# Wider channel products per mode, later weight loads and evenly queued block copies in a spectral kernel

### What is the reference?

```python
# layer 0: wavelet gate, 1x1 convolution, layer norm over channels, relu
u_k = x + up(g * u_LH) + up(g * u_HL)
y = einsum('bchw,oc->bohw', u_k, conv_w) + conv_b
t = relu(layernorm_over_channels(y) * ln_w + ln_b)

# layer 1: spectral convolution on the 20 x 20 lowest modes, then a blur
x_ht = dht_2d(t)
out_ht = zeros_like(t)
out_ht[:, :, :20, :20] = compl_mul2d(x_ht[:, :, :20, :20], w1)   # w1: (64, 64, 20, 20)
y = dht_2d(out_ht) / (H * W)
y = gaussian_smoothing_4d(y)          # over image, channel, h and w
return y * mask                       # abs(fftfreq(512)) <= 0.25
```

### What does the change do?

The matmul of a mode moves 64 columns of `pmix` where it moved two, and writes 64 columns of the bank; the next matmul writes over all but the first two. The columns beyond are those of the next modes, and `pmix` gets 31 modes of room behind its end. The loads of the mode weights 1, 2 and 3, of which the first stood among the last stores of the transform, all stand behind those stores and behind the load of the last 16 rows of `ft[3]`; this load moves from ScalarE's queue to SyncE's. Of the twelve block copies SyncE's queue issued eight and ScalarE's four; each now issues six.

```diff
+SPAN = 64
-        pmix = carve(400, 2)
+        pmix = carve(400 + SPAN // 2 - 1, 2)

-        def load_blocks(queue, parts):
+        def load_blocks(queue, parts, some=slice(0, 4)):
             for even, odd in parts:
-                for ga, gb, sh in ((0, 0, 0), (1, 1, 0), (1, 0, 1), (0, 1, 1)):
+                for ga, gb, sh in ((0, 0, 0), (1, 1, 0), (1, 0, 1), (0, 1, 1))[some]:
...
             load_spectrum(2)
-            sp_.wait_ge(spec, 1)
-            load_fifth(1)
             store_f(UNITS - LAG, 1)
...
             load_spectrum(3, 0, 112)
             store_f(UNITS - LAG + 1, 0)
             store_f(UNITS - LAG + 2, 1)
-            for v in (2, 3):
+            sp_.wait_ge(f_done, UNITS)
+            for s in range(2):
+                sp_.wait_ge(f_out[s], 32 * UNITS // 2)
+            load_spectrum(3, 112, 128)
+            for v in (1, 2, 3):
                 sp_.wait_ge(spec, v)
                 load_fifth(v)
...
-            load_blocks(sp_, ((0, HALF), (2 * HALF, 64 + HALF)))
+            load_blocks(sp_, ((0, HALF),))
+            load_blocks(sp_, ((2 * HALF, 64 + HALF),), slice(0, 2))
...
-            for s in range(2):
-                act.wait_ge(f_out[s], 32 * UNITS // 2)
-            act.dma_start(ft[3][112:128, :], f_dram[N - 16:N, :, :].rearrange("h k c -> h (k c)")).then_inc(ft_in[3], 16)
...
             load_blocks(act, ((64, 64 + 2 * HALF),))
+            load_blocks(act, ((2 * HALF, 64 + HALF),), slice(2, 4))
...
-                        last = pe.matmul(psum[64 * j:64 * j + 64, 2 + a // 8, at:at + 2], w_tiles[a // 2][:, i % FIFTH, :],
-                                         pmix[:, i, :], start=True, stop=True)
+                        last = pe.matmul(psum[64 * j:64 * j + 64, 2 + a // 8, at:at + SPAN], w_tiles[a // 2][:, i % FIFTH, :],
+                                         pmix[:, i:i + SPAN // 2, :].rearrange("p m b -> p (m b)"), start=True, stop=True)
```

More of the change, by code:

```diff
@@ L893, in _ @@
             for b, c in ((1, afar), (0, anear)):
-                dve.tensor_scalar(pmix[:, :, b], psum[:, 0, 0:400], c, None, ALU.mult).then_inc(pm, 1)
+                dve.tensor_scalar(pmix[:, 0:400, b], psum[:, 0, 0:400], c, None, ALU.mult).then_inc(pm, 1)
             dve.wait_ge(paired, 2)
@@ L897, in _ @@
             for b, c in ((0, afar), (1, anear)):
-                dve.scalar_tensor_tensor(pmix[:, :, b], psum[:, 1, 0:400], c, pmix[:, :, b], ALU.mult, ALU.add).then_inc(pm, 1)
+                dve.scalar_tensor_tensor(pmix[:, 0:400, b], psum[:, 1, 0:400], c, pmix[:, 0:400, b], ALU.mult, ALU.add).then_inc(pm, 1)
             dve.wait_ge(mode_done, 5)
```

### What did one profiled run look like?

The page is one execution under the profiler, slowest core; times in us unless marked ns, Lnnn a source line. Parts: engine busy times, 40 slices in busy tenths (PEclk is TensorE's granted clock), DMA queues, the critical chain, the costliest instruction groups (busy, mean ns, idle before and its releaser), DMA issues.

```text
span 2199.8 us, 105776 instructions
## 1 busy us (share of the span) xinstructions
PE 1908.7 (87%) x42144; PEld 1622.4 (74%) x42144; DVE 1816.3 (83%) x1991; ACT 1478.4 (67%) x2490; POOL 1216.5 (55%) x911
## 2 busy tenths in 40 slices
PE   7999999999999878888888888888888885857774
PEld 6999999999999866666666666666666663835543
DVE  4888888888888858999999999999999995048775
ACT  3666666666666557788888887888878874036554
POOL 1222222222222238999999999999999995013221
PEclk9999999999999989999999999999999998568777
DMA  4777788878778677776767767777677778359998
GB/s 128 228 236 234 233 237 237 237 236 235 235 235 237 177 264 262 236 243 229 237 232 243 238 229 237 237 239 234 233 238 242 229 278 290 108 133 300 287 286 266
DMA packets 321816, 515.59 MB, mean 234 GB/s; under 512 B 18810, under 2 KB 220538, under 8 KB 303866
## 3 DMA queue, kind: packets, MB, share of 16 engines
q1 hardware_dynamic: 284624, 478.15, 70.1%
q10 hardware_dynamic: 37146, 36.77, 5.0%
HBM read 333.01 MB, written 179.38 MB: 233 GB/s over the span
## 4 chain that ended last, share of the span: by engine, by line
PE 48%; issue 16%; DVE 11%; DMA 8%; ACT 7%; DVEq 5%; SPq 4%; ACTq 1%; POOL 1%; POOLq 0%
PE banks L986 19%; PE banks L1000 9%; PE banks L1041 6%; PE banks L1060 6%; DVEq L826 4%; DMA out<-arena 4%; DVE arena L826 4%; PE banks L1080 4%; DVE banks L826 3%; ACT arena L666 3%; ACT rmix L640 3%; DMA arena<-x 2%; PE banks L1149 2%; SPq L471 2%; DVE arena L795 1%
## 5 line engine op out<-in xcount | busy, mean ns | idle before, releaser
L514 POOL TENSOR_TENSOR arena<-arena 128x1024 f32<-128x1024 f32 x254 | 484.1, 1906 | 84.8 <-DVE arena L858 84.8
L517 POOL TENSOR_TENSOR arena<-arena 128x1024 f32<-128x1024 f32 x254 | 494.6, 1947 | 19.9
L986 PE MATMUL banks<-arena 128*64 128x134 f32 (+1 forms) x8192 | 491.2, 277 | 8.6 <-ACT arena L593 6.2
L500 POOL TENSOR_TENSOR arena<-arena 128x518 f32<-128x518 f32 x128 | 165.4, 1292 | 559.7 <-DVE arena L795 559.7
L986 PEld LDWEIGHTS banks<-arena 128*64 128x64 f32 x8192 | 463.9, 136 | 10.0 <-issue 9.6
L795 DVE RECIPROCAL arena<-arena 128x518 f32<-128x518 f32 (+1 forms) x136 | 448.2, 3296 | 4.7
L826 DVE SCALAR_TENSOR_TENSOR banks<-arena,banks 128x512 f32<-128x512 f32 x512 | 360.2, 748 | 88.2 <-PE banks L1080 87.6
L593 ACT ACTIVATE arena<-banks 128x512 f32<-128x512 f32 x512 | 265.0, 602 | 211.0 <-PE banks L986 203.2
L1041 PE MATMUL banks<-rmix,arena 128*128 128x256 f32 x1048 | 264.2, 395 | 118.8 <-ACT rmix L640 116.7
L826 DVE SCALAR_TENSOR_TENSOR arena<-arena,banks 128x512 f32<-128x512 f32 x512 | 346.4, 718 | 0.0
L672 ACT ACTIVATE arena<-arena 128x1024 f32<-128x1024 f32 x256 | 269.1, 1051 | 93.2 <-DVE arena L826 93.0
(11 more groups left out here) (84 smaller groups left out, 1967.1 us busy)
## 6 DMA issues: line engine op xcount, KB each, us to landing
arena<-x SPq DMA_DIRECT2D x256, 1024.0 KB, 6.0
out<-arena SPq DMA_DIRECT2D x128, 510.0 KB
out<-arena SPq DMA_DIRECT2D x128, 385.5 KB, 3.5
low_scratch<-arena ACTq DMA_DIRECT2D x128, 259.0 KB, 3.1
arena<-low_scratch SPq DMA_DIRECT2D x127, 259.0 KB, 3.7
out<-arena SPq DMA_DIRECT2D x128, 129.0 KB, 7.3
arena<-w_modes SPq DMA_DIRECT2D x5, 2560.0 KB, 16.4
f_scratch<-arena SPq DMA_DIRECT2D x256, 40.0 KB
```

The costliest lines, as they stand in the source:

```text
L514: pool.tensor_tensor(v, v, spread(rstd[s][:, 16 * g:16 * g + 16], [(1, 16), (0, C)]), ALU.mult).then_inc(vn_done, 1)
L517: pool.tensor_tensor(by_channel, by_channel, spread(lnq, [(2, C // 2), (0, 16), (1, 2)]), ALU.add).then_inc(vb_done, 1)
L986: last = pe.matmul(o[64 * e:64 * e + 64, :, 64 * m:64 * m + w], xs[s][:, m, at:at + 64], dwt_h[:, m, :, 0:w], start=(m == 0), stop=(m == C ...
```

### What were the times without the change?

| what | value |
|---|---|
| median of three runs | 2198.79 us |
| the profiled execution's own time | 2201.55 us |
| its span in the profile | 2199.8 us |
| TensorE (PE) busy | 1908.7 us (87%) |
| VectorE (DVE) busy | 1816.3 us (83%) |
| ScalarE (ACT) busy | 1478.4 us (67%) |
| GpSimd (POOL) busy | 1216.5 us (55%) |
| moved by DMA | 515.59 MB, 234 GB/s over the span |
| mean granted TensorE clock | 0.942 |
| channel products (L1149) on the chain of waits | from 1883.31 us on |
| first block copy (L360) issued | 1930.9 us |

### Did it help?

Run time went down by 1.0%.

The changed kernel takes 2178.75 us, the median of four runs (2174.96 to 2182.78), beside 2200.41 us for the kernel before (four runs, 2198.17 to 2205.70). The ratio is 0.9896 with a 95% interval of 0.9873 to 0.9919: 21.7 us, or 1.0%, faster. The profiled execution took 2178.82 us, with a span of 2177.0 us.

A forecast was written before the change was run, and what follows sets the result against it. The prediction took the serial chain of waits between the transform and the final synthesis to bound the kernel: 2198.8 - 12 (queue) - 14 (products) - 1 (block copies) = 2171.8 us, predicted as 2172 us, range 2163 to 2187.

The forecast's parts named there:

- The queue: Between transform and products: without weight loads ahead, the last stores take 14 us together and the load 3.5; 12 us saved.
- The granted clock in the products: Channel products: with 64 columns the engine looks busy and keeps its clock, where it had 0.50; 14 us saved.
- The 32 ns taken from a neighbouring form: Channel products: time per instruction taken from the first stage's 67-column matmuls, 262.4/8192, at clock 0.9 or more.
- The size of that term: Channel products: 41.52 us for 800 instructions become 25.6 us, 27 with some wait for weights; 14 us saved.
- the predicted wait for weights: Channel products: they barely wait for the later-started weight fifths, which takes them from 25.6 to 27 us.
- The block copies: Copies after the products: 1 us saved; four of 16 engines carry two rows each, however the copies are queued.
- The final synthesis only shifts: End of the kernel: the final synthesis follows its stores and only shifts; no saving counted.
- The strongest way to the other side: Products: clock stays at half, 51 us, and weights delay them or the queue gains only 5; 2203 us; chance slower 0.04.

### Why was the prediction right, and where it was off?

The change was predicted to save 27 us and to end at 2172 us; it saved 21.7 us and ended at 2178.75 us. Of the 7 us between the two times 1.6 are the kernel before, whose median rose from 2198.79 to 2200.41 us with one more run; in the rest the terms missed mostly in one direction, so the hit owes little to errors that cancel. The measured gain has two causes of nearly equal size in the full change, 10.7 us in the channel products and 11.3 us in the queue ahead of them, and each is shown by a run that has it alone. With only the 64 moving columns the kernel took 2180.01 us beside 2200.68 us, since the channel products (400 small matmuls, 800 instructions in the trace) fell from 41.5 to 23.6 us; with only the weight loads moved behind the transform's last stores and its last 16 rows it took 2187.32 us, since the last rows landed 11 us earlier. Together they gave less than the sum, because the earlier products run under the weight transfers and took 30.8 us.

- **The queue, 12 us predicted: right, 11.3 us measured.** The forecast was that the transform's last stores and its last load stood behind weight loads of 2.56 MB in the same transfer engines, and that they would take 14 and 3.5 us without them. With those gone, one store of 3.94 us and a load of 4.82 us took the place of 13.13, 7.61 and 8.88 us on the chain. The load of 320 KB took 1.3 us more than guessed; up to the end of the stores 7.3 us were won where the guess had 6.7. What the move of this load to SyncE's queue did by itself is not shown.
- **The granted clock in the products: the mechanism was right.** The forecast was that matmuls with 64 moving columns would keep the clock that those with two lose. With two the clock fell from 1.00 to 0.50 some 1.7 us after their start and stayed there for the other 39.8 us. With 64 it stayed at 1.00 for all 23.6 us where nothing interrupted. The columns cost nothing visible at either level of the clock: an instruction takes 29.5 ns at 1.00 against about 53 ns at 0.50. The 32 ns taken from a neighbouring form were a little too much.
- **The size of that term, "25.6 us, with some wait for weights 27, 14 saved": mis-sized, 10.7 us measured.** This is the term that was off. The products took 30.8 us, not 27. Undisturbed they take 23.6 us; 3.8 us went into two gaps, and about 3 us into two stretches at half clock, at the start (226 instructions took 8.23 us in place of 6.86) and after the second gap (445 took 14.79 us; 13.24 where the clock stayed up). The half clock at the start is not in every execution: two kernels with the same products and the same loads, which differ only in the block copies behind them, started at 1.00 and took 28.8 and 30.0 us, with gaps of 1.9 and 2.5 us. The gaps were not the predicted wait for weights: with all weights' traffic left, but only eight modes of each fifth read, they stayed at the same instructions (1.98 and 0.97 us), and with the traffic taken away they vanished (23.55 us). They are 256 instructions apart, and in all eight gaps of four traces the gap ended 2.3 to 2.6 us after a packet of instructions, however long it was: TensorE waited for its own code, which came late behind the weight traffic. No term of the forecast had a price for code.
- **What the forecast left out beside this.** The last rows' matmuls, 3.74 us before, took 4.54 us, and the fold of each mode with its negative, between them and the products, ran at clock 0.50 instead of 1.00: 1.5 us lost. The blur behind the products ran at 1.00 instead of 0.50: 1.3 us won.
- **The block copies, 1 us predicted: none measured.** They took 21.6 us with eight and four, with six and six, and with all twelve on one queue. The forecast's reason, that four of sixteen engines carried two rows each, was wrong twice. The share of 0.62 fits four engines with two rows and twelve with one, and it fits ten with two and six with none just as well; the small packets, 120 for 12 copies where copies of 16 rows have 192, speak for ten. And with sixteen rows, one for each engine, the copies took 21.6 us all the same. The rate was 6.1 to 6.4 GB/s for each row moved, with ten engines or sixteen.
- **"The final synthesis only shifts": right**, 247.4 us in both traces.

The strongest way to the other side was a clock that stays at half in spite of the columns. In the full change it was there for only 3 us at the start and for 3 us after the second gap.

### What carries over to other kernels?

Where a run of narrow matmuls is long enough for the granted clock to fall, look at the count of instructions in windows at either clock: if columns are free at that rate, moving more of them than are needed can keep the clock; here one changed size gave 18 us. Before moving a bulk load to overlap a stretch of unrolled code, ask what else comes through the same transfer engines, code included: two good changes that meet in one stretch can lose more than a quarter of their sum, here 8.5 of 30.3 us. The faster the engine runs through its code, the sooner it meets this: at half clock the same transfers caused no gap. And before spreading copies over queues, find what their rate goes with: rows, engines or queues.

### What did the runs show of the hardware?

- A 128x64 weight load with a matmul of 2 or of 64 moving fp32 columns took the same time: the first 1.5 us at clock 1.00 count 52 and 50 instructions, and half a microsecond at 0.50 counts 14 and 14 to 16. One takes 29.5 ns at 1.00 and 53 ns at 0.50.
- 800 such instructions with 2 columns, without a gap between them, lost the full clock 1.7 us after their start and had 0.50 for the other 39.8 us; with 64 columns they had 1.00 for all 23.6 us.
- TensorE stalled for 1.0 to 2.5 us at points 128 matmuls (256 instructions with the weight loads) apart while transfers ran at 320 to 450 GB/s and the products at clock 1.00. It did not stall without the transfers (23.55 us for 800), nor under them at clock 0.50 (41.05 us). Each stall ended 2.3 to 2.6 us after an instruction packet of about 16 KB, and these packets came 6.2 to 7.7 us apart under the transfers and 3.2 to 4 without.
- SBUF to SBUF copies of 10 KB rows ran at 128 GB/s on 20 neighbouring partitions with 0.64 of the engines busy, and at 98 to 100 GB/s on 16 partitions with 0.96 to 0.99 busy: engines that looked 99% busy moved less than engines that looked 64% busy.
